# The low parts of the context computed by GpSimd instead of VectorE in the main loop of a perceiver kernel

## What was changed

In the loop `context_low` moves from VectorE's program to GpSimd's, ahead of the feature sums of tiles 4, 8 and 12 and, for the small last chunk, behind the loop over the tiles. It waits for the same semaphore of ScalarE and raises the same one. VectorE keeps the four subtractions of batch 0 ahead of the loop.

```diff
@@ VectorE, loop over the batches
                     take_values(b, t)
                     if t == 4:
                         minus_maximum(1, 8 * b + 4, number(b, ("max", 3, 4)))
-                    if t % 4 == 0:
-                        context_low(b + 1, t // 4 - 1)
                     if t - 1 in KEYS_AFTER:
                         keys_low(b + 1, KEYS_AFTER[t - 1])
                 units(SLOTS_OF[CT - 1])
-                context_low(b + 1, CQ - 1)
                 minus_maximum(0, 8 * b + 8, number(b, ("next", 1, UNITS - 1)))
                 keys_low(b + 1, 2)
@@ GpSimd, loop over the batches
             with pool.Fori(0, B) as b:
+                def context_low(q):
+
+                    n = chunk_cols(q)
+                    pool.wait_ge(s["ch_ready"], 1 + CQ * (b + 1) + q + 1)
+                    at = slice(512 * q, 512 * q + n)
+                    nc.gpsimd.tensor_tensor(ctx_lo[:, :, at], raw[q % 2][:, :, 0:n], ctx_hi[:, :, at].bitcast(F32),
+                                            ALU.subtract).then_inc(s["cl_ready"], 1)
 
                 for t in range(1, CT):
                     n = tile_rows(t)
+                    if t % 4 == 0:
+                        context_low(t // 4 - 1)
                     pool.wait_ge(s["fk_ready"], 1 + CT * b + t + 1)
...
                     if t == 2:
                         spread_queries(b + 1)
+                context_low(CQ - 1)
                 queries_low(b + 1)
```

## The program it belongs to

```python
# x: [16, 64, 256], ctx_2048: [16, 1601, 256]
x = x + L0_xattn(layernorm(x), ctx_2048)   # softmax attention, 16 heads of 16
x = x + L0_attn(layernorm(x))
x = x + L0_ffn(layernorm(x))
x = x + L1_xattn(layernorm(x), ctx_2048)   # linear attention over the same context
x = x + L1_attn(layernorm(x))
x = x + L1_ffn(layernorm(x))
# L0_xattn: K = kv @ Wk.T + bk;  V = kv @ Wv.T + bv;  softmax(Q K / 4) V
# L1_xattn: k = feature_map(kv @ Wk.T);  kv_summary = k^T v;  k_sum = sum of k over the context
```

## The kernel as it stood

| what | value |
|---|---|
| time, median of 3 runs (lowest to highest) | 2304.29 us (2288.14 to 2306.46) |
| profiled execution, its time / its span | 2295.28 us / 2293.5 us |
| TensorE busy | 1914.7 us (83%) |
| VectorE busy | 1329.8 us (58%) |
| GpSimd busy | 811.2 us (35%) |
| ScalarE busy | 790.9 us (34%) |
| the subtraction on VectorE (L1386), 68 in all | 131.5 us, 1936 ns each |
| GpSimd's sum of exponentials (L1972), 144 in all | 353.0 us, 2452 ns each |
| one batch of the loop (GpSimd's L1969, from 811.22 to 896.25) | 85.03 us |

### One profiled run, no edit

How to read it: one execution, slowest core, us unless ns; L and a number is a source line. 1 busy time by engine, 2 the same in 40 slices (tenths; PEclk the granted TensorE clock), 3 DMA queues, 4 the chain that set the end, 5 groups by cost and what they waited for, 6 DMA issues and landing times.

```text
span 2293.5 us, 37472 instructions
## 1 busy us (share of the span) xinstructions
PE 1914.7 (83%) x12790; PEld 1405.3 (61%) x12790; DVE 1329.8 (58%) x2515; ACT 790.9 (34%) x1411; POOL 811.2 (35%) x574
## 2 busy tenths in 40 slices
PE   5899999999999999999999999757976999950860
PEld 3676776776676776776776677525445666630750
DVE  5676676676676676676676676486136555560013
ACT  3444444445445445445445445012101222200210
POOL 3445445445444444444444454151010000016016
PEclk9999999999999999999999999878988999975865
DMA  6011111111111111111111100200020000032744
GB/s 227 20 40 36 39 39 38 38 39 38 38 39 38 38 39 39 37 38 46 33 35 50 36 10 0 86 0 1 0 92 1 1 1 1 1 101 76 252 142 105
DMA packets 51387, 110.54 MB, mean 48 GB/s; under 512 B 9463, under 2 KB 24412, under 8 KB 50702
## 3 DMA queue, kind: packets, MB, share of 16 engines
q1 hardware_dynamic: 42382, 95.38, 12.8%
q0 software_dynamic: 4608, 10.37, 1.7%
q10 hardware_dynamic: 4352, 4.20, 0.6%
HBM read 96.42 MB, written 15.73 MB: 49 GB/s over the span
## 4 chain that ended last, share of the span: by engine, by line
PE 67%; DVE 12%; issue 8%; ACT 5%; POOL 5%; DMA 2%; DVEq 0%; ACTq 0%; POOLq 0%; SPq 0%
PE psum L677 8%; PE psum L653 7%; PE psum L557 5%; PE psum L518 5%; PE psum L559 4%; PE psum L558 4%; PE psum L671 4%; PE psum L601 4%; PE psum L648 4%; PE psum L990 2%; PE psum L1054 2%; ACT keys_parts L1111 2%; PE psum L856 2%; POOL gx_slots L2002 2%; DVE arena L1417 2%
## 5 line engine op out<-in xcount | busy, mean ns | idle before, releaser
L1972 POOL TENSOR_TENSOR arena<-arena 128x1024 f32<-128x1024 f32 x144 | 353.0, 2452 | 210.6 <-ACT arena L1161 210.6
L1417 DVE TENSOR_REDUCE arena<-psum 128x1 f32<-128x512 f32 x400 | 268.8, 686 | 142.9 <-PE psum L601 136.3
L1161 ACT ACTIVATE arena<-psum 128x512 f32<-128x512 f32 (+1 forms) x416 | 246.9, 597 | 189.2 <-PE psum L653 169.7
L653 PE MATMUL psum<-q_hi,keys_parts 128*128 128x256 f32 (+1 forms) x832 | 291.9, 374 | 0.0
L1148 ACT ACTIVATE arena<-arena 128x256 f32<-128x256 f32 (+1 forms) x209 | 87.2, 417 | 494.7 <-DVE arena L1474 494.7
L677 PE MATMUL psum<-arena 128*128 128x256 f32 (+1 forms) x832 | 235.2, 405 | 0.0
L653 PE MATMUL psum<-q_lo,keys_parts 128*128 128x256 f32 (+1 forms) x832 | 213.9, 279 | 0.0
L1456 DVE TENSOR_TENSOR keys_parts<-arena,keys_parts 64x512 fp32r<-64x512 f32 (+1 forms) x272 | 155.2, 571 | 97.0 <-ACT keys_parts L1111 93.0
L557 PE MATMUL psum<-w_hi,ctx_hi 128*128 128x512 f32 (+1 forms) x418 | 190.2, 455 | 25.5 <-ACT keys_parts L1111 25.5
L601 PE MATMUL psum<-keys_parts,q_max 128*128 128x512 f32 (+1 forms) x528 | 192.1, 395 | 15.2 <-DVE arena L1417 14.8
L1961 POOL TENSOR_TENSOR arena<-arena 128x256 f32<-128x256 f32 (+1 forms) x176 | 129.1, 733 | 175.4 <-DVE arena L1479 175.4
(11 more groups left out here) (276 smaller groups left out, 3540.6 us busy)
## 6 DMA issues: line engine op xcount, KB each, us to landing
arena<-in_ctxT SPq DMA_DIRECT2D x48, 512.0 KB, 4.4
arena<-in_ctx SPq DMA_DIRECT2D x48, 512.0 KB, 3.6
arena<-in_w_gu SPq DMA_DIRECT2D x16, 768.0 KB, 7.2
arena<-in_w_dn SPq DMA_DIRECT2D x16, 384.0 KB, 7.2
gx_slots<-zeros SPq DMA_DIRECT2D x1, 4096.0 KB
arena<-gx_slots SPq DMA_DIRECT2D x16, 256.0 KB, 4.3
eo_slots<-arena ACTq DMA_DIRECT2D x16, 256.0 KB, 6.9
arena<-in_w_q SPq DMA_DIRECT2D x1, 2048.0 KB, 8.0
```

The source lines that it names most:

```text
L653: mm = nc.tensor.matmul(sbank[0:n, c, g * 4 * S:(g + 1) * 4 * S], keys_parts[:, 2 * c + g, t * P:t * P + n], part[:, 2 * c + g].rearrange( ...
L1161: nc.scalar.activation(PT[t % 2][0:n, c], sbank[0:n, c], ACT.Exp).then_inc(s["exp_done"], 1)
L1417: ins = nc.vector.tensor_reduce(maxq[:, u:u + 1, q], bank[:, 0:n], AX, ALU.max)
L1972: nc.gpsimd.tensor_tensor(accP[0:n], accP[0:n], PT[t % 2][0:n], ALU.add).then_inc(s["acc_done"], 1)
```

## Measured

The kernel now needs 1.8% more time.

The changed kernel took 2338.05 us (2331.14 to 2339.92, 4 runs) beside 2299.51 us for the kernel before: a ratio of 1.0183, 95% interval 1.015 to 1.0217. Both are slower; the size differs, and the profiles say where.

What follows compares the result with a forecast made beforehand. TensorE was taken to set the pace: 85 us per batch, busy for 80. Some 4.8 us per batch, 77 over 16 batches, less what is hidden, plus some for lower clock, gave about 65 us: 2368 us, between 2285 and 2410.

Steps and rivals of the forecast that it cites:

- VectorE's relief is worth little: Main loop: four subtractions per batch leave VectorE, about 8 us, but most of these overlapped TensorE's work.
- GpSimd has room in total, and its row without gaps is what costs: Main loop: GpSimd, busy 40 of 85 us, has room for three 2.4 us operations; longer gapless rows hold up VectorE.
- VectorE stays out for the whole row: Tile 4 and batch end: a small VectorE step waits until GpSimd's whole gapless row ends, at tile 4 about 860.0 to 865.4.
- Tile 4: Three GpSimd operations back to back delay VectorE's maxima step, the diagonal and the features TensorE awaits, about 2.8 us later.
- The keys of chunk 2 start 0.9 us later: End of the batch: the low part of chunk 2, subtracted on GpSimd, comes 0.9 us later.
- The transpose of the maxima comes 2 us later: End of the batch: behind five GpSimd operations, the maxima that TensorE's transpose waits for come about 2 us later.
- A lower clock adds some: Main loop: longer waits may lower TensorE's clock and add some time; no separate size given.
- The sum: Main loop: some 4.8 us per batch, 77 us over 16 batches, less what is hidden plus some for clock: about 65 us.
- the end of the batch: Five GpSimd operations run from 824.2 to about 832.8; the maxima come about 2 us later, though the 3.61 us subtraction is gone.

Runs made afterwards that it cites:

- the first timing: All four subtractions moved to GpSimd, against the kernel before: 2338.05 us beside 2299.51, ratio 1.0183.
- the first profile: First profiled execution of the kernel with all four subtractions on GpSimd, against the kernel before: 15 batches took 1304.5 us against 1282.1.

## Looking back

### Why the prediction was right in its direction and in the kind of wait, wrong at tile 4, and too large

**The main cause.** In these traces VectorE's small steps of the maxima (all but the first, a reduction) and its low keys do not run beside a GpSimd operation. With the subtractions on GpSimd, five of its operations run without a gap at the end of a batch, from 835.88 to 844.02 us in one of them, and VectorE's last tiny step of the maxima takes 2.39 us, until the fifth, the low parts of the next queries, is done. The low keys behind it come 1.16 us later, and so do TensorE's next matmuls, which wait until ScalarE has split the last chunk's keys, which waits for the low keys. Per batch, in the mean of eleven, the loop lost 0.89 us at this end (from tile 12's features to those of the next batch's tile 0), 0.34 in the three tiles after it, where TensorE was at 1.2 GHz for longer, and 0.33 at tile 4. With only that fifth operation held back until VectorE's low keys were done, and all four subtractions still on GpSimd, the kernel took 2300.4 us beside 2297.64 before (ratio 1.0001, interval 0.9976 to 1.0026), where the change on the same chip took 2325.05 us (ratio 1.0105, 1.0073 to 1.0138). That end then took 15.26 us, against 16.84 with the change and 15.95 before.

**VectorE's relief is worth little: right.** It no longer runs four subtractions per batch. The loop still got longer, 86.96 instead of 85.47 us per batch.

**GpSimd has room in total, and its row without gaps is what costs: right.** Its subtractions of 512 columns took 2.35 to 2.37 us, near the 2.4 forecast; the row at the end of a batch is where the loop lost most.

**VectorE stays out for the whole row: wrong, and the step that made the number too large.** It was taken from one operation of the kernel before that waited for two GpSimd operations in turn. After the change, of six small steps that were held up in one batch, one stayed out until a second operation, begun while it waited, was done (3.01 us); the others lost at most one operation's time.

**Tile 4, forecast 2.8 us per batch: measured 0.33.** The forecast had three GpSimd operations in a row hold up VectorE's steps there, and with them the features that TensorE awaits. VectorE got in after the first of the three. From the end of tile 4's features to the matmul that needs tile 5's went 6.14 us before (859.49 to 865.63) and 6.47 after (873.18 to 879.65). What hid the rest is mostly that VectorE's own subtraction of 1.23 us was gone from this place, and the 0.57 us for which VectorE had waited for TensorE's transpose. The same 0.33 us stands in every run with the first two chunks moved and in none without. With these alone moved, 15 batches took 1281.4 us, against 1282.1 before. The end of the batch hid the loss: it took 15.5 us in each of eleven batches, against 15.95 in the mean before, where in four of eleven batches the clock was at 1.2 GHz for 6.8 us and the end took 16.5 to 16.8.

**The keys of chunk 2 start 0.9 us later: right, 0.85, but by itself it did not make the loop longer.** Measured from the end of tile 12's features, 2.03 us before and 2.88 after. The delay stayed in the kernel at ratio 1.0001.

**The transpose of the maxima comes 2 us later: wrong in place, about right in kind.** It came 0.14 us earlier (7.39 instead of 7.53 us after tile 12's features), since the small subtraction of 3.61 us was gone. What came late was the step behind it, and with it the low keys, by 1.16 us (8.66 instead of 7.50). The forecast had looked only at the step that TensorE waits for directly.

**A lower clock adds some: right, and it is the smaller part.** In the batch compared, TensorE was at 1.2 GHz for 6.8 instead of 3.4 us from its longer wait on. With 1.55 us lost there, less 0.59 where the kernel before had waited for VectorE and this one no longer did, the 1.16 us had become 2.12 at the next maxima. Filling that wait with matmuls brought the clock from 0.96 to 0.99 in the loop and gave back 0.4 us per batch, nearly all in tiles 1 to 3. At the end of the batch TensorE then waited for VectorE, and ends that ran wholly at 2.4 GHz took 16.5 to 16.7 us, against 15.5 in such batches before.

**The sum.** Forecast were about 65 us in the loop, from 4.8 us per batch; the loop lost 22.4 us, 1.49 per batch (2.35 in the batch compared). The step that was mis-sized is tile 4, 2.8 us forecast and 0.33 measured; the end of the batch, forecast at 2 us, lost 0.89 and 0.34 in the tiles behind it. That the first timing, 38.5 us, came nearer to the forecast was luck: behind the loop the first profile lost another 17.1 us, and a second profile of the same kernel was 5.4 us shorter than before there.

**What stays open.** The kernel before with the queries' low parts held back in the same way was not run, so it is not shown whether the subtractions would cost time against that kernel. Why TensorE's clock falls more in one execution than in another, at the end of a batch and in the last stage, the experts, where its mean granted clock was 0.66 in one profile of the changed kernel and 0.86 in the other, was not tried.

### What to carry to other kernels

Before moving an operation to an idle GpSimd, list VectorE's steps that will run beside it, the tiny ones too, and follow the chain behind each: a step of 0.17 us can take as long as the GpSimd operation it meets. What matters is less GpSimd's share of busy time than rows of its operations without a gap; a wait that keeps an operation whose result is not yet needed out of VectorE's serial stretch can be worth as much as the move costs (the ratio here went from 1.0105 to 1.0001). And split a difference between two profiles by stage before explaining it: here about two fifths of the first one lay in code that had not changed.

### What the runs showed of the hardware

The lockout also took VectorE steps with a single input in SBUF: a scaling of 8 elements to bf16 took 1.42 us and a cast of 16 elements 2.33 us beside GpSimd's subtraction, 0.17 without it, while a reduction of 16 elements at the same place took 0.17 us beside it. The Trainium skill ("SBUF — State Buffer", "Who interferes with whom") says that casts and scalings can enter modes that use the port pair shared with GpSimd, and that a reduction does not contend; the trace agrees with these numbers. The page also says, of VectorE's modes with two ports, that whoever issues first gets the pair for its whole instruction. Here one VectorE step with two inputs in SBUF, issued at 838.30 while a GpSimd operation ran, waited for that and for the next, which started at 838.89, until 841.29; the measurement decides, and an engine that waits is not always next. It can be: with the low parts of the queries held back until the maxima were on the diagonal, the same step, between the same two operations, took 0.65 us in each of twelve batches, against 3.02 in the changed kernel. What decides between the two was not found.
